# Reordering the edges of a graph-attention and mixture-of-experts kernel: front, last groups, routing and tail

### What does this kernel compute?

```python
# layer 1: graph attention, x1 = x + gnn(layernorm(x), adj)
v, q, k = relu(xn @ Wv + bv), relu(xn @ Wq + bq), relu(xn @ Wk + bk)
att = softmax(q @ k.T * mask - 9e15 * (1 - mask))
x1 = x + relu((att @ v) @ Wo + bo)
# layer 2: two of eight experts for each graph
xl = layernorm(x1)
logits = mean(xl over the nodes) @ Wr + br          # one row of 8 for each graph
rw = softmax(logits); rw = softmax(rw * capacity_scale(rw))
top_w, top_i = top_k(rw, 2); top_w = softmax(top_w)
h = gelu(xl @ W1[e] + b1[e]);  y = h @ W2[e] + b2[e]
out = x1 + layernorm(sum_k top_w[k] * y[top_i[k]] + xl) * gamma + beta
```

### Which lines change?

- Front: six fillers at once instead of four, the transpose of the bias rows, four more. The bias transpose goes behind the transposes of group 0 into another bank, and ScalarE instead of VectorE copies the result; the wait for the copied biases moves from the start of TensorE's program to the scores of group 0.
- Last groups: the relu of group 13 stands before the exponentials of group 14 on ScalarE; VectorE instead of GpSimd adds it to x. For group 15 VectorE writes x1 minus its mean, TensorE multiplies that by the inverse root as a weight instead of by ones, and GpSimd scales the centred tile once the means are in PSUM.
- Routing: the transposes of groups 14 and 15 stand behind the second routing product on TensorE and ahead of the fillers; the copy of group 14's transposes stands behind the exponentials of the second softmax on ScalarE.
- Tail: beta is added to groups 10 to 15 before the expert stage. In the last step of the expert stage ScalarE normalises group 13 beside the first two gelus instead of the last two; GpSimd finishes the first half of group 13 before the root of group 14.

```diff
-WARM_START = (4, 4)
+WARM_START = 6
+    SHIFTED = 6
...
@@ gpsimd, drain
-                g = GROUPS - DRAIN
-                pool.wait_ge(rel_ready, g + 1)
-                nc.gpsimd.tensor_tensor(group(x_res, g), group(x_res, g), rel[:, :],
-                                        ALU.add).then_inc(x1_ready, 1)
...
+                pool.wait_ge(mean_in_psum, 1)
+                for j in range(G):
+                    b = (GROUPS - 1) * G + j
+                    op = nc.gpsimd.tensor_scalar(graph(xl_res, b), graph(xl_res, b),
+                                                 drain_rstd[:, DRAIN - 1, j:j + 1], 0.0,
+                                                 ALU.mult, ALU.add)
+                op.then_inc(last_xl_ready, 1)
@@ gpsimd, expert stage
-                if live(g):
+                if g < GROUPS - SHIFTED:
                     shift(g)
...
             pool.wait_ge(late_w_in, 16 * 5)
+            pool.wait_ge(xl_ready, GROUPS - 1)
+            for g in range(GROUPS - SHIFTED, GROUPS):
+                shift(g)
             pool.wait_ge(experts_ready, 3)
             for g in range(GROUPS):
                 group_step(0, g)
-            root(GROUPS - 2, 0)
...
-            for n in range(2):
-                scale_half(GROUPS - 3, n, n + 1)
-                add_half(GROUPS - 3, n, n + 1)
+            scale_half(GROUPS - 3, 0, 1)
+            add_half(GROUPS - 3, 0, 1)
+            root(GROUPS - 2, 0)
+            scale_half(GROUPS - 3, 1, 2)
+            add_half(GROUPS - 3, 1, 2)
@@ scalar, step and drain
+                    if g == 0:
+                        act.wait_ge(cols_in_psum, 1)
+                        nc.scalar.activation(bias_cols[:, :], b_s[:, 0:3], ACT.Copy
+                                             ).then_inc(cols_ready, 1)
+                        nc.scalar.activation(w1v[:, :, FF:W1C],
+                                             b_s[:, 3:NROWS].rearrange("p (e c) -> p e c", e=E),
+                                             ACT.Copy).then_inc(cols_ready, 1)
...
+                relu_y(g, g % 2)
                 exponentials(g + 1, (g + 1) % 2)
                 keep_v(g + 2)
                 keep_probT(g + 1)
-                relu_y(g, g % 2)
                 exponentials(g + 2, g % 2)
@@ scalar, routing and expert stage
-            keep_xlT(GROUPS - 2, b_v)
             act.wait_ge(route_dve, 7)
...
+            keep_xlT(GROUPS - 2, b_v)
             keep_xlT(GROUPS - 1, b_w)
...
+                first = 0 if halves else G // 2
...
-                    if units and j >= 2:
-                        unit(g - 2, 2 * j - 4, c % 2, halves)
-                        unit(g - 2, 2 * j - 3, c % 2, halves)
+                    if units and first <= j < first + G // 2:
+                        unit(g - 2, 2 * (j - first), c % 2, halves)
+                        unit(g - 2, 2 * (j - first) + 1, c % 2, halves)
@@ vector
-                    bias_columns()
...
+                dve.wait_ge(rel_ready, g - 1)
+                nc.vector.tensor_tensor(group(x_res, g - 2), group(x_res, g - 2), rel[:, :],
+                                        ALU.add).then_inc(x1_ready, 1)
                 dve.wait_ge(adj_in[g], 16)
...
-                dve.wait_ge(drain_root, 3)
-                for j in range(G):
-                    nc.vector.tensor_scalar(graph(xl_res, lo + j), graph(x_res, lo + j),
-                                            drain_neg_mean[:, 2, j:j + 1], drain_rstd[:, 2, j:j + 1],
-                                            ALU.add, ALU.mult).then_inc(last_xl_ready, 1)
+                for j in range(G):
+                    op = nc.vector.tensor_scalar(graph(xl_res, lo + j), graph(x_res, lo + j),
+                                                 drain_neg_mean[:, 2, j:j + 1], None, ALU.add)
+                op.then_inc(last_xc_ready, 1)
@@ tensor
-            keep_busy(b_p, WARM_START[0])
+            keep_busy(b_p, WARM_START)
             pe.wait_ge(ident_ready, 1)
-            pe.wait_ge(rows_in, 16 * 4)
-            nc.tensor.transpose(b_t[:, 0:NROWS], bias_rows[:, :],
-                                ident[0:NROWS, 0:NROWS]).then_inc(cols_in_psum, 1)
-            keep_busy(b_p, WARM_START[1])
-            pe.wait_ge(cols_ready, 2)
-            pe.wait_ge(qkv_w_in, 16 * 3)
...
                     transposes(b_t, group(xl_res, g), xnT_in_psum)
+                    if g == 0:
+                        pe.wait_ge(rows_in, 16 * 4)
+                        nc.tensor.transpose(b_s[:, 0:NROWS], bias_rows[:, :],
+                                            ident[0:NROWS, 0:NROWS]).then_inc(cols_in_psum, 1)
+                        pe.wait_ge(qkv_w_in, 16 * 3)
...
-                for j in range(G):
-                    pe.wait_ge(last_xl_ready, j + 1)
-                    op = mean_of(g, j)
+                pe.wait_ge(last_xc_ready, 1)
+                pe.wait_ge(drain_root, DRAIN)
+                for j in range(G):
+                    op = mean_of(g, j, drain_rstd[:, DRAIN - 1, j:j + 1])
                 op.then_inc(mean_in_psum, 1)
...
-            transpose_xl(b_v, GROUPS - 2)
-            transpose_xl(b_w, GROUPS - 1)
             pe.wait_ge(route_dve, 3)
             nc.tensor.matmul(b_s[0:GRAPHS, E:2 * E], r1[:, 2:3].broadcast_to([GRAPHS, GRAPHS]),
                              rt[:, 1, :], start=True, stop=True).then_inc(route_pe, 1)
+            transpose_xl(b_v, GROUPS - 2)
+            pe.wait_ge(last_xl_ready, 1)
+            transpose_xl(b_w, GROUPS - 1)
             keep_busy(b_p, WARM[1])
```

More of the change, by code:

```diff
@@ L207, in build @@
         pool_prep = sem("pool_prep")
+        last_xc_ready = sem("last_xc_ready")
         drain_root, drain_ln_ready = sem("drain_root"), sem("drain_ln_ready")
@@ L439, in drain @@
                                             ALU.pow).then_inc(drain_root, 1)
+                    pool.wait_ge(drain_root, n + 1)
                     if n < DRAIN - 1:
-                        pool.wait_ge(drain_root, n + 1)
                         nc.gpsimd.tensor_tensor(drain_neg_mr[:, n, :], drain_neg_mean[:, n, :],
@@ L498, in group_step @@
                     wait(pool, scaled, g - 2)
-                    wait(pool, shifted, g - 2)
+                    wait(pool, shifted, min(SHIFTED + g - 2, GROUPS))
                     add(g - 3)
             pool.wait_ge(late_w_in, 16 * 5)
+            pool.wait_ge(xl_ready, GROUPS - 1)
+            for g in range(GROUPS - SHIFTED, GROUPS):
+                shift(g)
             pool.wait_ge(experts_ready, 3)
@@ L515, in add_half @@
                 pool.wait_ge(half_scaled, count)
-                pool.wait_ge(shifted, g + 1)
+                pool.wait_ge(shifted, GROUPS)
                 nc.gpsimd.tensor_tensor(half(x_res, g, n), half(x_res, g, n), half(xl_res, g, n),
                                         ALU.add).then_inc(half_final_ready, 1)
-            for n in range(2):
-                scale_half(GROUPS - 3, n, n + 1)
-                add_half(GROUPS - 3, n, n + 1)
+            scale_half(GROUPS - 3, 0, 1)
[3 more added lines that the diff above has]
+            add_half(GROUPS - 3, 1, 2)
             scale_half(GROUPS - 2, 0, 3)
@@ L724, in _ @@
         def _(dve):
[L725 to L731, removed]
             def step(s):
@@ L1135, in step @@
                     pe.wait_ge(k_ready, g + 1)
+                    if g == 0:
+                        pe.wait_ge(cols_ready, 2)
                     wait(pe, scores_masked, g)
@@ L1170, in step, with mean_of @@
                 project(wv_sb, b_v, v_in_psum, v_ready)
-            def mean_of(g, j):
+            def mean_of(g, j, weight=ones[:, 0:1]):
                 at = (g - (GROUPS - 5)) * G + j
-                return nc.tensor.matmul(b_k[:, at:at + 1], graph(xl_res, g * G + j), ones[:, 0:1],
+                return nc.tensor.matmul(b_k[:, at:at + 1], graph(xl_res, g * G + j), weight,
                                         start=True, stop=True)
```

### What did one profiled run look like?

How to read it: one execution, slowest core, us unless ns; L and a number is a source line. 1 busy time by engine, 2 the same in 40 slices (tenths; PEclk the granted TensorE clock), 3 DMA queues, 4 the chain that set the end, 5 groups by cost and what they waited for, 6 DMA issues and landing times.

```text
span 263.6 us, 6957 instructions
## 1 busy us (share of the span) xinstructions
PE 245.8 (93%) x1782; PEld 211.6 (80%) x1783; DVE 177.0 (67%) x806; ACT 204.4 (78%) x658; POOL 195.9 (74%) x291
## 2 busy tenths in 40 slices
PE   6899999999999999998898999999999999999980
PEld 4557667767777777667786999999999999999980
DVE  3666778888888887767642765665666565665674
ACT  2268888998898988888738468888888888888880
POOL 4455677887777788764401296989999999999996
PEclk9999999999999999999979999999999999999996
DMA  6999974000000000000012433354444453444423
GB/s 181 267 291 292 288 218 135 1 0 4 0 1 2 0 1 1 4 0 2 1 37 86 147 122 114 106 154 144 143 158 161 131 153 126 153 149 151 127 65 110
DMA packets 39551, 27.86 MB, mean 106 GB/s; under 512 B 2651, under 2 KB 37046, under 8 KB 39526
## 3 DMA queue, kind: packets, MB, share of 16 engines
q1 hardware_dynamic: 38848, 27.12, 35.4%
q10 hardware_dynamic: 582, 0.27, 0.4%
q0 software_dynamic: 96, 0.20, 0.2%
HBM read 14.90 MB, written 4.23 MB: 73 GB/s over the span
## 4 chain that ended last, share of the span: by engine, by line
PE 65%; ACT 17%; POOL 5%; issue 5%; DMA 3%; DVE 2%; SPq 1%; DVEq 0%; POOLq 0%; ACTq 0%
ACT prob L551 9%; PE bank_q L1159 5%; PE bank_q L1278 5%; PE bank_y L1119 5%; PE bank_y L1278 5%; PE bank_w L1289 5%; PE bank_v L1289 5%; PE bank_t L1289 5%; PE bank_k L1278 5%; PE bank_s L1289 5%; PE bank_k L1159 5%; PE bank_p L1278 4%; PE bank_p L1111 4%; ACT rel L558 4%; PE bank_t L1111 3%
## 5 line engine op out<-in xcount | busy, mean ns | idle before, releaser
L390 POOL TENSOR_SCALAR xl_res<-x_res,neg_mean,rstd 128x128 f32<-128x128 f32 x114 | 55.1, 498 | 20.2 <-DVE rstd L765 20.2
L456 POOL TENSOR_TENSOR x_res<-x_res,beta_bc 128x512 f32<-128x512 f32 x16 | 20.4, 1272 | 11.0 <-DVE w_bc L998 11.0
L400 POOL TENSOR_TENSOR score<-score,neg_mask 128x512 f32<-128x512 f32 x15 | 19.1, 1273 | 10.4 <-DVE score L795 8.6
L691 ACT ACTIVATE xl_res<-xl_res,neg_mr,rstd (+1 forms) x60 | 26.8, 514 | 0.0
L683 ACT ACTIVATE hT<-bank_p,w_pick 128x128 f32<-128x128 f32 x64 | 18.4, 373 | 9.7 <-PE bank_p L1278 9.7
L683 ACT ACTIVATE hT<-bank_k,w_pick 128x128 f32<-128x128 f32 x64 | 18.3, 370 | 9.4 <-PE bank_k L1278 9.4
L551 ACT ACTIVATE prob<-score,neg_max 128x128 f32<-128x128 f32 x64 | 25.0, 412 | 0.3 <-DVE neg_max L778 0.3
L488 POOL TENSOR_TENSOR xl_res<-xl_res,b2bc 128x512 f32<-128x512 f32 x15 | 19.1, 1273 | 7.6 <-DMA b2bc<-bias_scratch 7.6
L683 ACT ACTIVATE hT<-bank_q,w_pick 128x128 f32<-128x128 f32 x64 | 18.4, 379 | 4.4 <-PE bank_q L1278 4.2
L1111 PEld LDWEIGHTS bank_t<-ident,xl_res 128*128 128x128 f32 x116 | 13.4, 140 | 10.4 <-issue 7.2
L1119 PEld LDWEIGHTS bank_y<-vw,probT 128*128 128x128 f32 x120 | 15.7, 191 | 7.2 <-issue 6.7
(11 more groups left out here) (169 smaller groups left out, 722.2 us busy)
## 6 DMA issues: line engine op xcount, KB each, us to landing
w_pick<-w_sb SPq DMA_DIRECT2D x64, 129.0 KB, 2.0
x_res<-in_x SPq DMA_DIRECT2D x16, 256.0 KB, 5.5
b2bc<-in_adj SPq DMA_DIRECT2D x16, 256.0 KB, 5.8
b2bc<-bias_scratch SPq DMA_DIRECT2D x15, 256.0 KB, 3.4
out<-x_res SPq DMA_DIRECT2D x13, 256.0 KB, 3.4
w_sb<-in_L_ffn_W SPq DMA_DIRECT2D x1, 1024.0 KB, 7.2
out<-x_res SPq DMA_DIRECT2D x4, 128.0 KB, 1.9
out<-x_res ACTq DMA_DIRECT2D x2, 128.0 KB, 2.1
```

Of the source, the lines that this page charges most:

```text
L390: op = nc.gpsimd.tensor_scalar(graph(xl_res, g * G + j), graph(x_res, g * G + j), neg_mean[:, par, n:n + 1], rstd[:, par, n:n + 1], ALU.ad ...
L456: nc.gpsimd.tensor_tensor(by_graph(group(x_res, g)), by_graph(group(x_res, g)), repeat(beta_bc[:, :], G), ALU.add).then_inc(shifted, 1)
L691: last = nc.scalar.activation(graph(xl_res, g * G + j), graph(xl_res, g * G + j), ACT.Identity, scale=rstd[:, at, j:j + 1], bias=neg_mr[:, ...
```

### What were the times without the change?

| what | value |
|---|---|
| median of 3 runs | 267.81 us (264.31 to 269.82) |
| the profiled execution's own time, and its span | 265.42 us, 263.6 us |
| busy: TensorE, ScalarE, GpSimd, VectorE | 245.8, 204.4, 195.9, 177.0 us |
| mean granted TensorE clock | 0.984 |
| granted clock in 125 to 130, 130 to 135, 135 to 140 us | 1.00, 0.74, 0.92 |
| L456 adding beta, GpSimd, mean of one, 16 of them | 1.272 us |
| L558 relu of one graph, ScalarE, mean of one | 0.369 us |
| L551 exponential of one graph, ScalarE, mean of one | 0.412 us |
| L1159 projection of a group, on the chain of waits | 0.86 us |

### What was predicted before the run?

TensorE runs expert products back to back from 143 to 254 us, untouched; four edges change. Terms -2.2 + 0.4 - 0.1 - 0.3 = -2.2 us give 265.6 from 267.81, stated as 265.3 us, range 262.3 to 268.0.

### Faster or slower?

Run time went up by 0.65%.

| | before | after |
|---|---|---|
| median, 20 runs each | 265.88 us (263.48 to 270.07) | 267.36 us (265.36 to 270.19) |
| ratio after to before | | 1.0065, 95% interval 1.0034 to 1.0097 |
| the profiled execution's own time, and its span | 265.42 us, 263.6 us | 266.19 us, 264.3 us |
| busy: TensorE, ScalarE, GpSimd, VectorE | 245.8, 204.4, 195.9, 177.0 us | 245.0, 204.4, 197.3, 181.7 us |

The change made the kernel slower by about 1.7 us (0.0065 of 265.9); the forecast was 2.2 us faster. The forecast of 265.3 us started from 267.81 us, the median of three runs; twenty runs of the same kernel give 265.88.

What follows compares the result with a forecast made beforehand.

Steps and rivals of the forecast that it cites:

- front: Start of the kernel: group 0's transposes begin near 7.3 us, 2.4 us earlier, of which 2.2 us is kept.
- last groups: End of layer 1: relu of group 13 before group 14's exponentials moves products and transposes back about 0.5 us; loss 0.4 us.
- routing: Between the layers: second product about 0.5 us sooner, fourth graph's weight load 0.5 us earlier; gain 0 to 0.3 us.
- tail: End of the kernel: six beta additions of 1.27 us leave GpSimd; gain 0.3 us if VectorE's scalars are less disturbed.
- the strongest way to the other side: First transposes: gaps lower TensorE's clock, projections double for two groups, over 3 us lost, time about 269 us.

### Why was the prediction wrong?

The forecast was 265.3 us, 2.2 us faster through a front shorter by 2.2, the last groups longer by 0.4, routing shorter by 0.1 and the tail shorter by 0.3. The time rose by 0.65%, some 1.7 us. Two steps failed. Routing, forecast to gain a little, lost, above all through six additions on GpSimd that the change moved into it; that is why the kernel became slower. The front, the largest term, gained nothing that the time shows; that is why nothing made up for it.

- **Routing, said to gain 0 to 0.3 us: the wrong step that turned the sign, and the main cause.** The forecast weighed TensorE's order alone. It counted the six beta additions only as work that leaves the end of the kernel, and put no cost on the stretch between the layers, where they went. Moving only these additions there in the kernel before made it slower by 0.55% (interval 0.21 to 0.89%), 1.5 us with 0.6 to 2.4 as its bounds.

  VectorE and GpSimd got into each other's way: with additions of 1.27 us running, a scaling of 64x8 elements took 1.12 us instead of 0.22, a product of two small tiles 0.95 instead of 0.16, two small multiplications for the positions of the chosen weights 1.95 instead of 0.23, and two copies of weights 2.34 instead of 0.50. Without the additions in this stretch all four were back at their old lengths, and with two additions only the first two were long. From VectorE's copy of the means, with which routing starts, to TensorE's first output product 13.13 us passed with six additions, 11.70 with two and 11.56 with none; taking them out of the changed kernel lowered its ratio from 1.0065 to 1.0039 (0.9992 to 1.0086), which isn't clear of noise.

  The long ones scale or copy from SBUF or read two SBUF tiles; reciprocals, one of them from PSUM, and a maximum weren't held up. The additions ended at 133.08, 134.30, 135.52 and 136.74 us, and the first four operations that were held up at 133.10, 134.32, 135.54 and 136.76: each ended with an addition, and each of the six lost between 0.57 and 1.15 us. This is what the Trainium skill, page "SBUF — State Buffer", section "SBUF: two separate sides", states: GpSimd and VectorE's two-port or two-input instructions share a pair of ports, and whichever starts first has it "for the whole instruction". The trace agrees, for GpSimd too: the addition that began at 136.70, 0.02 us behind a weight copy that wasn't held up, took 1.58 us instead of 1.27.
- **The front, said to gain 2.2 us: wrong as a baseline and wrong in what it kept.** This is the largest term of the forecast, and it measured nothing. Its first half came as said: transposes at 7.32 us (forecast 7.3), and a lead of 1.75 us in this pair of profiles. But the profile of before was a late one. In two other profiles with the same old front group 1's transposes began at 12.08 us, not 13.71: TensorE, which had to wait for the bias rows until 6.23 us in the late one, went on at 5.46 and 5.07, and its second four fillers took 1.99 and 2.72 us instead of 3.49. Against such executions earlier transposes buy nothing, through a dependency that the forecast left out: ScalarE copies group 0's transposes only behind its work on group 1's root. That copy began at 10.38 us in the late profile, and at 8.44 to 8.77 us in the seven others, with the new front and the old. And the new front leaves TensorE half idle from 6 to 10 us; in two of four profiles with it the granted clock then fell to 0.50, two projections took 1.96 and 1.89 us, and group 1's transposes were back at 13.6 to 13.8. With the new front alone the ratio was 0.9998 (0.9947 to 1.0049). With three fillers in its gap the clock stayed in the one profile taken, and the ratio was 0.9962 (0.9927 to 0.9996). The forecast had named this fall as the strongest way to the other side, with about 3 us; it cost 1.7 and came in only some executions.
- **The order of the routing products and transposes, the rest of that step.** The second product did come earlier, and the positions of the chosen weights with it by 0.40 us. TensorE stood idle for 1.12 us before it, its clock returned 2.1 us later, and its fillers ended behind the weight copies; in all four profiles with this order the clock stood at 0.50 for 6.8 us around routing, in the four with the old order for 3.4. The ratio with this part alone was 1.0026 (0.9992 to 1.0060), so neither a gain nor a loss in the time is shown.
- **The last groups, said to lose 0.4 us: right in sign, and near in size.** From group 15's first projection to the copy of the means 17.68 us passed instead of 17.32, and 17.55 in two other profiles with the new end of layer 1. Which of its changes costs this wasn't tested.
- **The tail, said to gain 0.3 us: right.** From TensorE's last output product to GpSimd's last addition 5.39 us passed instead of 5.67; VectorE's addition of epsilon took 0.17 us instead of 0.44, since GpSimd was idle. It was the additions' leaving that did it: with beta moved and nothing else this stretch took 5.45 us, with the tail's new order and no beta moved 5.75. The forecast used this contention for the tail and didn't ask for it in the routing, where the additions went.

The three parts that were timed alone add up to 0.55 + 0.26 - 0.02 = 0.79%, against the measured 0.65% (0.34 to 0.97); only the first of them is clear of zero. The last groups and the tail weren't timed alone. Across the expert stage, from the first output product to the last, the profiles range from 111.93 to 112.64 us among all the kernels, with 112.11 before and 112.54 after; why wasn't tested.

### What carries over to other kernels?

An idle engine is not a free engine: before work is moved into its idle time, look at what the neighbour that shares ports with it does there, and count up to one whole instruction of the moved work for each short dependent operation that can be held up; here 7.6 us of "free" GpSimd work (six additions of 1.27) cost 1.5 us (0.6 to 2.4). A gain read at the start of one profile needs a second profile of the same kernel, as the moment at which transfers land and the clock changes moves it by 1.6 us. Where TensorE is made to start earlier, fill the gap that this opens, or the clock may take the gain back.

### What did the runs show of the hardware?

- A VectorE instruction of 64x8 elements took up to 1.12 us instead of 0.22 beside GpSimd additions of 1.27 us, though it moves almost nothing; it ended 0.02 us behind the end of an addition, so what it loses is the rest of GpSimd's instruction, whatever its own size. GpSimd lost little: its six additions took 7.75 us, four of them 1.27 each and the two that met the weight copies 1.58 and 1.31.
- TensorE's granted clock fell to 0.50 without a long idle stretch: in the front after four microseconds in which it was busy for about half, with no gap over 1.2 us; and at the end of layer 1 near 130 to 132 us after three microseconds in which it was about 90% busy, mostly with products of one column.
- The granted clock of the first microseconds can't be trusted as a column: it reads 1.00 from the start in every profile, but the same eight filler instructions took 3.49 us in one and 1.99 us in another, as with the clock at half and at full.
